# Attention's joints and the products for keys and values

### What does this kernel compute?

```python
qkv = (x @ w_qkv.T).reshape(B, N, 3, C)          # x: layer norm of the tokens
q, k, v = heads(qkv)                             # d = 32
q, k = relu(q), relu(k)
v_pad = pad(v, ones)                             # one row of ones
vk = einsum('bhen,bhdn->bhed', v_pad, k)
out = einsum('bhed,bhdn->bhen', vk, q)
out = out[:, :, :-1] / (out[:, :, -1:] + EPS)
x = x + out @ w_proj.T + b_proj
x = x + wkv(layernorm(x), ctx)                   # recurrence over tokens
x = x + ffn_of_chosen_half(layernorm(x))
```

### Which lines change?

- In keys and values, the high part of the tokens is multiplied with the high and the low part of the weights in one matmul of 512 columns, which go to the two halves of a bank; the low part of the tokens is multiplied with the high weights into the first half.
- ScalarE copies the second half to `kv_part`; VectorE adds it to the first half into `kv_sum`; the split into high and low parts then reads `kv_sum`. A bank is free again after the addition.
- `add_x1` now holds the sum alone; its statistics are `stats_x1`, later in VectorE's list, and the sum goes ahead of `low_o`.
- `stats_a` and `deviation_a` of tile 3 of the next batch go to the end of the batch before (in batch 0 they stay).
- The last splitting of the projection's weights goes from GpSimd to VectorE.

```diff
@@ -120,6 +120,8 @@
             kk = Tools(nc, kv_only, "attk")
             kv = kk.sb("kv", [P, 2, TT, 258], F32R)
             kv_hi, kv_lo = kv[:, 0], kv[:, 1]
+            kv_part = kk.sb("kv_part", [P, 256])
+            kv_sum = kk.sb("kv_sum", [P, 256])
             stage_raw = kk.sb("stage_raw", [P, 2, C])
             stage_pair = kk.sb("stage_pair", [P, 2, 2, C], F32R)
         with ExitStack() as before_queries:
@@ -145,6 +147,7 @@
         w_stored = [m.sem(f"w_stored{s}") for s in range(2)]
         w_loaded = [m.sem(f"w_loaded{s}") for s in range(2)]
         wp_stored, wp_in = m.sem("wp_stored"), [m.sem(f"wp_in{h}") for h in range(2)]
+        kv_part_ready, kv_summed = m.sem("kv_part_ready"), m.sem("kv_summed")
         kv_main, kv_hi_ready, kv_lo_ready = m.sem("kv_main"), m.sem("kv_hi_ready"), m.sem("kv_lo_ready")
         kv_free, vk_done, ones_set = m.sem("kv_free"), m.sem("vk_done"), m.sem("ones_set")
         kvb_step = m.sem("kvb_step")
@@ -240,7 +243,7 @@
                 sp.dma_start(w_att[i * P:(i + 1) * P, :], w[:, i % 2].rearrange("p h n -> p (h n)").bitcast(F32)).then_inc(w_stored[i % 2], 16)
 
             def store_wp(j):
-                sp.wait_ge(w_lo_ready, 12 + j + 1)
+                sp.wait_ge(w_lo_ready, 12 + j + 1 + (j == 2))
                 for part, a in enumerate((act_hi, act_lo)):
                     sp.dma_start(w_att[(12 + j) * P:(13 + j) * P, part * 2048:(part + 1) * 2048].rearrange("p (k n) -> p k n", k=KT),
                                  wp_view(a, j).bitcast(F32)).then_inc(wp_stored, 16)
@@ -461,9 +464,16 @@
                 dve.tensor_tensor(act_lo[:, :, t * P:(t + 1) * P], turn_ps.rearrange("p a (k t) -> p (a k) t", t=P),
                                   act_hi[:, :, t * P:(t + 1) * P].bitcast(F32), ALU.subtract).then_inc(xt_lo, 1)
 
+            def sum_kv(b, g, t):
+                n = b * 64 + g * 8 + t
+                dve.wait_ge(kv_part_ready, n + 1)
+                if n:
+                    dve.wait_ge(kv_lo_ready, n)
+                dve.tensor_tensor(kv_sum[:], ps[:, n % 3, 0:256], kv_part[:], ALU.add).then_inc(kv_summed, 1)
+
             def low_kv(b, g, t):
                 n = b * 64 + g * 8 + t
-                bank = ps[:, n % 3, :]
+                bank = kv_sum
                 dve.wait_ge(kv_hi_ready, n + 1)
                 dve.scalar_tensor_tensor(kv_lo[:, t, 0:P], bank[:, 0:P], 0.0, kv_hi[:, t, 0:P].bitcast(F32), ALU.max, ALU.subtract)
                 dve.tensor_tensor(kv_lo[:, t, P:2 * P], bank[:, P:2 * P], kv_hi[:, t, P:2 * P].bitcast(F32),
@@ -504,6 +514,9 @@
                 dve.wait_ge(proj_done, b * 16 + t // 2 * 4 + 3 + s)
                 dve.wait_ge(xb_ready, n + 1)
                 dve.tensor_tensor(x_tok[:, s, :], ps[:, s * 4:s * 4 + 2, :].rearrange("p a n -> p (a n)"), x_tok[:, s, :], ALU.add).then_inc(x1_ready, 1)
+
+            def stats_x1(b, t):
+                n, s = b * 8 + t, t % 2
                 dve.wait_ge(x1_ready, n + 1)
                 for h in range(2):
                     dve.bn_stats(b_stats[:, h, :], x_tok[:, s, h * HALF:(h + 1) * HALF]).then_inc(b_step, 1)
@@ -662,8 +675,10 @@
                             dve.memset(p[:, 0:1], 0.0).then_inc(p_carried, 1)
                             dve.memset(q[:, 0:1], 0.0).then_inc(q_carried, 1)
                         if t:
+                            sum_kv(b, g, t - 1)
                             low_kv(b, g, t - 1)
                         elif g:
+                            sum_kv(b, g - 1, TT - 1)
                             low_kv(b, g - 1, TT - 1)
                         if b and g == 0 and t == 0:
                             add_x1(b - 1, 7)
@@ -674,10 +689,12 @@
                             stats_a(b, t + 3)
                         if g == 0 and t + 1 < TT:
                             low_xt(b, t + 1)
-                        if g == 0 and t == 0:
+                        if b == 0 and g == 0 and t == 0:
                             stats_a(b, 3)
                         if g == 0 and t <= 4:
                             norm_a(b, t + 3)
+                        if b and g == 0 and t == 0:
+                            stats_x1(b - 1, 7)
                         if g and t == 2:
                             head_blocks(b, g - 1)
                         if g and t == 3:
@@ -685,6 +702,7 @@
                         if b and g == 0 and t == 7:
                             norm_x1(b - 1, 7)
                         side(kv_tick(b, g, t))
+                sum_kv(b, KT - 1, TT - 1)
                 low_kv(b, KT - 1, TT - 1)
                 for u in range(UNITS):
                     if u == 1:
@@ -700,14 +718,19 @@
                         low_o(b, u - 14)
                     side(q_tick(b, u))
                 attend(b, 15)
+                if b == 0:
+                    dve.wait_ge(w_hi_ready, 16)
+                    dve.tensor_tensor(wp_view(act_lo, 3), w_raw[:, 1, :].rearrange("p (k n) -> p k n", k=KT),
+                                      wp_view(act_hi, 3).bitcast(F32), ALU.subtract).then_inc(w_lo_ready, 1)
                 for i in range(16):
                     if i == 15 and b + 1 < B:
                         low_xt(b + 1, 0)
                     if i >= 3 and i % 4 in (3, 0):
                         done = (i - 3) // 4 * 2 + (1 if i % 4 == 0 else 0)
+                        add_x1(b, done)
                         if done + 2 < TT:
                             low_o(b, done + 2)
-                        add_x1(b, done)
+                        stats_x1(b, done)
                         if i % 4 == 3:
                             norm_x1(b, done)
                     if i >= 4 and i % 4 == 1:
@@ -717,9 +740,12 @@
                             stats_a(b + 1, i // 2 - 4)
                         if i in (9, 11, 13):
                             norm_a(b + 1, i // 2 - 4)
+                        if i == 15:
+                            stats_a(b + 1, 3)
                     for tick in p_ticks(b, i):
                         side(tick)
             add_x1(B - 1, 7)
+            stats_x1(B - 1, 7)
             norm_x1(B - 1, 7)
 
         @block.gpsimd
@@ -781,7 +807,7 @@
                     for t in range(TT):
                         if b and g == 0 and t == 0:
                             deviation_x1(b - 1, 7)
-                        if g == 0 and t <= 4:
+                        if g == 0 and (1 if b else 0) <= t <= 4:
                             deviation_a(b, t + 3)
                         if b == 0 and g and t == 3:
                             low_w(g + 1)
@@ -802,12 +828,13 @@
                     side(q_tick(b, u))
                 if b == 0:
                     low_wp(2)
-                    low_wp(3)
                 for i in range(16):
                     if i >= 3 and i % 4 in (3, 0):
                         deviation_x1(b, (i - 3) // 4 * 2 + (1 if i % 4 == 0 else 0))
                     if 4 <= i < 16 and i % 4 in (2, 3):
                         add_bias(b, i // 4 * 2 + i % 4 - 2)
+                    if b + 1 < B and i == 15:
+                        deviation_a(b + 1, 3)
                     if b + 1 < B and i in (8, 10, 12):
                         deviation_a(b + 1, i // 2 - 4)
                     for tick in p_ticks(b, i):
@@ -841,8 +868,15 @@
 
             def high_kv(b, g, t):
                 n = b * 64 + g * 8 + t
-                bank = ps[:, n % 3, :]
                 act.wait_ge(kv_main, n + 1)
+                if n:
+                    act.wait_ge(kv_summed, n)
+                act.activation(kv_part[:], ps[:, n % 3, 256:512], ACT.Copy).then_inc(kv_part_ready, 1)
+
+            def high_kv_rest(b, g, t):
+                n = b * 64 + g * 8 + t
+                bank = kv_sum
+                act.wait_ge(kv_summed, n + 1)
                 if g == 0 and t == 3:
                     act.wait_ge(tr_done, b * 8 + 3)
                 if g == 0:
@@ -929,8 +963,10 @@
                     for t in range(TT):
                         if t:
                             high_kv(b, g, t - 1)
+                            high_kv_rest(b, g, t - 1)
                         elif g:
                             high_kv(b, g - 1, TT - 1)
+                            high_kv_rest(b, g - 1, TT - 1)
                         if g == 0 and t + 1 < TT:
                             high_xt(b, t + 1)
                         if g and t == 3:
@@ -945,6 +981,7 @@
                             turned_k(b - 1, 7)
                         side(kv_tick(b, g, t))
                 high_kv(b, KT - 1, TT - 1)
+                high_kv_rest(b, KT - 1, TT - 1)
                 for u in range(UNITS):
                     if b == 0 and u == 0:
                         act.wait_ge(start_set, 3)
@@ -1027,10 +1064,14 @@
                     if b and t == 0:
                         pe.wait_ge(x1_ready, b * 8 - 1)
                 if n >= 3:
-                    pe.wait_ge(kv_lo_ready, n - 2)
+                    pe.wait_ge(kv_summed, n - 2)
```

(8 more changed lines are left out.)

### What did one profiled run look like?

How to read it: one execution, slowest core, us unless ns; L and a number is a source line. 1 busy time by engine, 2 the same in 40 slices (tenths; PEclk the granted TensorE clock), 3 DMA queues, 4 the chain that set the end, 5 groups by cost and what they waited for, 6 DMA issues and landing times. The chain is left out here.

```text
span 3199.6 us, 43111 instructions
## 1 busy us (share of the span) xinstructions
PE 3113.7 (97%) x17176; PEld 2708.0 (85%) x17176; DVE 1914.9 (60%) x3022; ACT 974.0 (30%) x1718; POOL 431.5 (13%) x253
## 2 busy tenths in 40 slices
PE   7999999999999999999997999999999999999998
PEld 7998789988799978999876888878888888888887
DVE  5236574568855678634764875797667875531111
ACT  3322223322243322322111552255415552111110
POOL 2332121110321102211021000100001000100000
PEclk9999999999999999999998999999999999999999
DMA  7766557655476555677645667776696767755552
GB/s 282 287 248 251 203 183 287 256 218 198 162 276 259 217 210 185 222 279 301 223 143 215 249 230 293 299 263 233 238 348 230 266 243 284 284 212 190 202 193 105
DMA packets 222135, 757.47 MB, mean 237 GB/s; under 512 B 17648, under 2 KB 116208, under 8 KB 170352
## 3 DMA queue, kind: packets, MB, share of 16 engines
q1 hardware_dynamic: 143184, 682.34, 57.6%
q10 hardware_dynamic: 73120, 55.58, 5.2%
q0 software_dynamic: 5632, 16.80, 1.4%
HBM read 578.48 MB, written 188.76 MB: 240 GB/s over the span
## 5 line engine op out<-in xcount | busy, mean ns | idle before, releaser
L59 PE MATMUL att_ps<-att_w,att_act_hi 128*128 128x256 f32 x2048 | 585.7, 286 | 0.0
L60 PE MATMUL att_ps<-att_w,att_act_hi 128*128 128x256 f32 x2048 | 580.8, 284 | 0.0
L61 PE MATMUL att_ps<-att_w,att_act_lo 128*128 128x256 f32 x2048 | 580.4, 283 | 0.0
L59 PE MATMUL att_ps<-att_act_hi,att_w 128*128 128x512 f32 x1024 | 408.8, 399 | 23.9 <-DVE att_x_tok L506 10.0
L59 PE MATMUL mix_o_ps<-mix_down_w,mix_h_hi 128*128 128x512 f32 x1024 | 402.8, 393 | 5.2 <-issue 4.6
L59 PE MATMUL mix_hy_ps<-mix_xT_hi,mix_up_w 128*128 128x512 f32 x1024 | 403.0, 394 | 2.5 <-DVE mix_xT_lo L1712 2.5
L61 PE MATMUL att_ps<-att_act_hi,att_w 128*128 128x512 f32 x1024 | 403.9, 394 | 0.0
L60 PE MATMUL att_ps<-att_act_lo,att_w 128*128 128x512 f32 x1024 | 402.6, 393 | 0.0
L61 PE MATMUL mix_hy_ps<-mix_xT_hi,mix_up_w 128*128 128x512 f32 x1024 | 400.3, 391 | 0.0
L60 PE MATMUL mix_hy_ps<-mix_xT_lo,mix_up_w 128*128 128x512 f32 x1024 | 399.8, 390 | 0.0
L61 PE MATMUL mix_o_ps<-mix_down_w,mix_h_lo 128*128 128x512 f32 x1024 | 399.4, 390 | 0.0
(11 more groups left out here) (213 smaller groups left out, 4946.1 us busy)
## 6 DMA issues: line engine op xcount, KB each, us to landing
mix_up_w<-w_split SPq DMA_DIRECT2D x128, 1024.0 KB, 5.3
mix_down_w<-w_split SPq DMA_DIRECT2D x64, 2048.0 KB, 7.9
att_w<-w_att SPq DMA_DIRECT2D x52, 2048.0 KB, 8.2
w_split<-attk_stage_pair SPq DMA_DIRECT2D x64, 1024.0 KB, 5.0
attk_stage_raw<-w_ffn SPq DMA_DIRECT2D x64, 512.0 KB, 8.8
w_att<-att_w SPq DMA_DIRECT2D x12, 2048.0 KB, 12.1
att_x_tok<-x SPq DMA_DIRECT2D x36, 512.0 KB, 4.8
both_x<-w_kvqp SPq DMA_DIRECT2D x16, 1024.0 KB, 8.4
```

The lines of the kernel that those rows point to most:

```text
L59: pe.matmul(out, w_hi, x_hi, start=start, stop=False)
L60: pe.matmul(out, w_hi, x_lo, start=False, stop=False)
L61: return pe.matmul(out, w_lo, x_hi, start=False, stop=stop)
```

### How fast was the old version?

| What | Value |
|---|---|
| time, median of three | 3199.52 us |
| the profiled execution | 3201.41 us, span 3199.6 us |
| TensorE matmuls | 3113.7 us busy, 97%, 17176 instructions |
| VectorE | 1914.9 us busy, 60%, 3022 instructions |
| ScalarE | 974.0 us busy, 30%, 1718 instructions |
| GpSimd | 431.5 us busy, 13%, 253 instructions |
| L468, VectorE, 128x128 from PSUM | 289 ns each, 256 of them |
| L1641, VectorE, 128x512 from PSUM | 689 ns each, 224 of them |
| mean clock granted to TensorE | 0.991 of full |

### What did the forecast say?

The prediction took TensorE to bound the kernel where the change acts. Its terms, 27 us from fewer products plus 16 at the joints minus 13 in the first groups, gave 30 us saved: 3170 us, range 3145 to 3200.

### Faster or slower?

The edit cost 0.53% of the run time.

The changed kernel takes 3216.17 us (median of five, 3215.76 to 3217.63), 1.0053 of the kernel before, 95% interval 1.0039 to 1.0066: some 17 us slower. The profiled execution has a span of 3214.7 us, 15.1 above the one before.

A forecast was written before the change was run, and what follows sets the result against it.

The forecast's parts named there:

- That VectorE has room in steady tiles: Keys and values: VectorE, busy 54%, has room in steady tiles for the added work of about 1.0 us per tile.
- The prediction's way to end slower: Keys and values: round trip delays VectorE's side work; TensorE waits 0.25 us per tile, 64 us, near 3234; slower: chance 0.13.
- The products' pace: Keys and values: a pair taking 0.347 us replaces three products of 0.120 each; 2048 triples save about 27 us.
- The joints: Between attention batches: earlier sums, moved statistics and VectorE's last weight splitting end most of two TensorE waits, saving 16 us.
- The loss in the first group: First head pair of each batch: VectorE also makes awaited transposed tokens; 0.8 us in four tiles of four batches, 13 us lost.

The follow-up runs named there:

- the joints' part of the change alone: The changed kernel with three products of 256 columns and the direct split from PSUM, as in the kernel before: 3191.55 us, 0.9972 of the kernel before.

### Why was the prediction wrong?

It said 3170 us, faster; the kernel took 3216.17 and is slower.

**The main cause** is a term the prediction did not have. The change moves the source of the split into high and low parts from PSUM to SBUF, so both inputs of the split lie in SBUF, and it stands still while GpSimd splits weights in SBUF: up to 3.5 us for an instruction of 0.29. TensorE then waited 20.7 us in all for finished splits, in 13 stops, where it had not waited for them before. With the same operations in the same order but the sum kept in PSUM, the kernel took 3195.14 us, 21 less. With GpSimd's splittings cut to 64 columns and the split still in SBUF, no split was stretched and the time was 3201.30 us, 15 less; the same cut on the kernel before gave 0.9994, nothing that can be measured. It is clearest in the first batch, past its first group: 172.2 us in the changed kernel, 160.8 with either of these edits, and 164.1 in the kernel before with the cut and without it. With the joints' part of the change alone the kernel took 3191.55 us; against that, the products cost 24.6 us with the sum in SBUF and 3.6 with it in PSUM, so about 21 us are the collision.

The sign stood in the trace before. A product of VectorE's with both inputs in SBUF, off TensorE's path, normally takes 0.29 us and took up to 2.45 (count: duration ns min/median/max); with GpSimd's splittings cut, the longest was 0.295.

```profile
L480 DVE TENSOR_TENSOR att_kvb<-att_kvb,att_mask x32: 291/292/2453, 61.0 to 1516.1; 128x128 f32<-128x128 f32 x32
```

**That VectorE has room in steady tiles**, the tiles past the first group of each batch, was the step that failed: the prediction put the copy and the addition at nothing there. By its own pace of the products these groups would have become some 24 us shorter (7/8 of its 27); they became 17.0 longer. It was argued from a busy share of 54% in a stretch of the third batch. The share is 65% there now, so room was left, but a share says nothing of an instruction that stands still because of another engine. The prediction's way to end slower was that the round trip between ScalarE and VectorE delays VectorE's in-order list. It foresaw the wait of TensorE but not its main cause: with the round trip kept and the sum in PSUM, that wait was 5.7 us, not 20.7. These 5.7 us are of the kind that it described: three stops, each behind a wait of VectorE for a load of the recurrence, of 2.5 to 7.0 us, while such waits of up to 5.3 us stopped no product of keys and values in the kernel before.

**The products' pace** was the right mechanism, too large. The pair of 512 and 256 columns, which replaces three products of 256, was put at 0.347 us by adding the paces of two streams of equal width, a gain of 27 us. In the first batch of the kernel with the sum in PSUM, where nothing stops it, a group of eight tiles went from 24.78 to 24.30 us: 0.0075 us a pair instead of 0.013, which would make 15 us over 2048 pairs.

**The joints** were put at 16 us and gave 10 by themselves (0.9972 of the kernel before, 0.9961 to 0.9983). In the changed kernel, moving the sum ahead of the splitting of the attention's output moved the wait on to that splitting: 10.0 us behind the one became 7.9 behind the other. VectorE's taking the last splitting of weights left 3.9 of 6.2 us.

**The loss in the first group** of each batch, where the tokens are also normalised and turned, was right in its mechanism and near in size: 13 us were forecast, and the traces show these groups 8.8 us longer in the changed kernel. With the sum in PSUM they were 191.9 us, and with the old products in these groups alone 180.8 us; the whole kernel then took 3185.20 instead of 3195.14 us.

By the traces the span's 15.1 us are +8.8 in the first groups, +17.0 in the others, -8.1 between the batches, and -2.9 in the rest behind the last batch's products, with 0.2 at the start (to rounding). What remains open is whether the change itself makes the loads of the recurrence come later; no run took that apart.

### What carries over to other kernels?

When a change moves an operand of a VectorE instruction from PSUM to SBUF, ask what GpSimd does meanwhile: here a second SBUF input made a 0.29 us instruction last as long as a GpSimd one of 2.4 us and more, and the busy share did not show it, while the minimum, median and maximum of the durations did. In this kernel the sum was 21 us better left in the PSUM bank it was made in. Where one engine's list sets the pace, as in the first group here, each hand-over to another engine and back counts: a list 1.0 us longer a tile cost 10 us over the four first groups. So such a change may pay in some stages and be better left out of others: left out of the first groups, and with the sum in PSUM, it gave 3185.20 us, the fastest kernel here.

### What did the runs show of the hardware?

A stop can cost more than its own length. The longest in the changed kernel, 3.6 us, is in the fourth batch. ScalarE, whose copy feeds the addition, had stood 3.7 us for a load of staged weights; then the two splits took 1.31 and 2.42 us, and TensorE waited (start us, duration us):

```profile
1485.04 1.06 ACT L860 ACTIVATE attk_stage_pair<-attk_stage_raw 128x1024 fp32r<-128x1024 f32 x1 [3.73 <-DMA attk_stage_raw<-w_ffn]
...
1491.12 0.47 PE L1091 MATMUL att_ps<-attk_kv 128*128 128x130 f32 x1 [3.62 <-DVE attk_kv L479]
...
1491.71 0.63 PE L1071 MATMUL att_ps<-att_w,att_act_hi 128*128 128x512 f32 x1
...
1497.02 0.39 PE L1071 MATMUL att_ps<-att_w,att_act_hi 128*128 128x512 f32 x1
```

In the stretch behind it the granted clock is lower (start and end, length, busy us of PE, PEld, DVE, ACT, POOL, then clock, DMA share, GB/s):

```profile
1480.00:1490.00 10.00, 7.49 (x45) 6.33 (x43) 4.31 (x9) 3.87 (x9) 3.82 (x2) 1.00 0.65 247
1490.00:1500.00 10.00, 8.88 (x38) 7.82 (x39) 7.36 (x15) 2.19 (x8) 0.91 (x1) 0.66 0.71 291
1500.00:1510.00 10.00, 10.00 (x62) 8.86 (x61) 3.85 (x15) 3.07 (x10) 0.00 (x0) 1.00 0.99 376
```

A mean of 0.66 over 10 us is 6.8 us at 1.2 instead of 2.4 GHz, some of it still within the stop. The tile behind the stop took from 1491.71 to 1497.02, 5.31 us, where an undisturbed one takes 24.30 / 8 = 3.04: 2.3 us lost on top of a 3.6 us wait.
